# First expert layer, two norms and the q, k, v projections as one stream over groups of 512 tokens, in two-part float32r

## The edit

The phases `f1n`, `f1r`, `f1e` and `ap` become one phase `fr`. In iteration g the engines work on the experts of group g, the first norm and the routing of group g + 1, the second norm and the q and k projections of group g - 1, and the rotation of k, the v projection and the stores of group g - 2; two iterations more drain it. The transposed tokens stay in SBUF. Expert and projection weights and the transposed tokens are split into a float32r copy and the float32r remainder, and each product is three float32r matmuls (`SPLIT`), small parts first. ScalarE writes the copy of the tokens, GpSimd the remainder. Routing is done per group, with a running count of the tokens of each expert; norm, transposes and router stay float32. The expert products have three PSUM buffers instead of four. `qkv_phase` goes; `norm_phase` is no longer called; the second expert layer stays as it was.

```diff
--- before.py
+++ after.py
-def qkv_phase(nc, name, xnT, wts, biases, tables, parts, v_out):
...
+def need(eng, sem, value):
+    if not (isinstance(value, int) and value <= 0):
+        eng.wait_ge(sem, value)
+def front_phase(nc, name, x, x1, weights, biases, consts, tables, parts, v_out):
+    We, Wqk, Wv, Wr = weights
     bqk_in, bv_in = biases
+    ident_in, before_in, order_in = consts
     cos_in, sin_in = tables
+    EP = 2
+    NP = E // EP
+    CHUNKS = TG * NP
+    STEPS = TG * E
+    NB = 3
...
+        weh, wel = sb("weh", [P, NC, E, D], F32R), sb("wel", [P, NC, E, D], F32R)
+        pq_in, pv_in = sb("wqk", [P, NC, 4, P]), sb("wv", [P, NC, D])
+        wqh, wql = sb("wqh", [P, NC, 4, P], F32R), sb("wql", [P, NC, 4, P], F32R)
+        wvh, wvl = sb("wvh", [P, NC, D], F32R), sb("wvl", [P, NC, D], F32R)
...
+        xg = [sb(f"x{u}", [P, TG, D]) for u in range(2)]
+        xn = [sb(f"xn{k}", [P, TG, D]) for k in range(2)]
+        xt = [sb(f"xt{k}", [P, NC, GT]) for k in range(2)]
+        xh = [[sb(f"xh{k}{u}", [P, NC, GT], F32R) for u in range(2 - k)] for k in range(2)]
+        xl = [[sb(f"xl{k}{u}", [P, NC, GT], F32R) for u in range(2 - k)] for k in range(2)]
...
+        pe_s = [ps(f"ps{k}") for k in range(NB)]
+        pT = [ps(f"pT{c}") for c in range(NC)]
+        pq = [ps(f"pq{k}") for k in range(2)]
+        pz = ps("pz")
+        pl, pp = pz[:, 0:TG * E], pz[:, D:D + TG * E]
...
+        SPLIT = [(1, 0), (0, 1), (0, 0)]
...
+        def iterations(eng, body):
+            for g in range(2):
+                body(g, g, 0)
+            with loop(nc, eng, 1, NG // 2 - 1) as it:
+                for u in range(2):
+                    body(it * 2 + u, u, it)
+            for g in range(NG - 2, NG + 2):
+                body(g, g % 2, g // 2)
...
+                def turn(k, n):
+                    need(pe, s_xn[k], n + 1)
+                    if k == 0:
+                        need(pe, s_ev[1], n - 1)
+                        need(pe, s_ev[0], n)
+                    elif isinstance(n, int):
+                        need(pe, s_ev[0], min(n + 2, NG))
+                    else:
+                        pe.wait_ge(s_ev[0], n + 2)
+                    for c in range(NC):
+                        for i in range(TG):
+                            last = pe.transpose(pT[c][:, i * P:(i + 1) * P],
+                                                xn[k][:, i, c * P:(c + 1) * P], ident[:, :])
+                    last.then_inc(s_tr[k], 1)
+                def router(n):
+                    need(pe, s_ev[0], n + 1)
+                    need(pe, s_sel, n)
                     for i in range(TG):
                         for c in range(NC):
+                            last = pe.matmul(pl[:, i * E:(i + 1) * E], xt[0][:, c, i * P:(i + 1) * P], wr[:, c, :],
+                                             start=(c == 0), stop=(c == NC - 1))
+                    last.then_inc(s_lg, 1)
+                def positions(n):
+                    need(pe, s_ch, n + 1)
+                    need(pe, s_rm, n)
+                    pe.matmul(pp, before[:, :], chosen[:, :, :].rearrange("p i e -> p (i e)"), start=True, stop=False)
+                    pe.matmul(pp, ones[:, :], pre[:, :, :].rearrange("p i e -> p (i e)"), start=False, stop=True)\
+                      .then_inc(s_pp, 1)
+                def experts(g, u, i):
+                    if i == 0:
+                        need(pe, s_xl[0], g + 1)
+                    for k in range(NP):
+                        n = i * NP + k
+                        if n == 0:
+                            need(pe, s_ac, g * STEPS)
+                        elif n >= NB:
+                            pe.wait_ge(s_ac, g * STEPS + EP * (n - NB + 1))
+                        for t, (a, b) in enumerate(SPLIT):
+                            for c in range(NC):
+                                last = pe.matmul(pe_s[n % NB][:, :], (xh, xl)[a][0][u][:, c, i * P:(i + 1) * P],
+                                                 (weh, wel)[b][:, c, EP * k:EP * (k + 1), :].rearrange("p e f -> p (e f)"),
+                                                 start=(t == 0 and c == 0), stop=(t == len(SPLIT) - 1 and c == NC - 1))
+                        last.then_inc(s_mm, 1)
+                def rotary(n, w):
+                    if w == 0:
+                        need(pe, s_xl[1], n + 1)
+                        need(pe, s_vc, n)
+                    else:
+                        need(pe, s_qe, n * 2 + 1)
+                    for h in range(2):
+                        for t, (a, b) in enumerate(SPLIT):
+                            for c in range(NC):
+                                last = pe.matmul(pq[h][:, :], (wqh, wql)[b][:, c, 2 * w + h, :], (xh, xl)[a][1][0][:, c, :],
+                                                 start=(t == 0 and c == 0), stop=(t == len(SPLIT) - 1 and c == NC - 1))
+                    last.then_inc(s_qk, 1)
+                def values(n):
+                    need(pe, s_qe, n * 2 + 2)
+                    for i in range(TG):
+                        for t, (a, b) in enumerate(SPLIT):
+                            for c in range(NC):
+                                last = pe.matmul(pq[i // 2][:, (i % 2) * D:(i % 2 + 1) * D],
+                                                 (xh, xl)[a][1][0][:, c, i * P:(i + 1) * P], (wvh, wvl)[b][:, c, :],
+                                                 start=(t == 0 and c == 0), stop=(t == len(SPLIT) - 1 and c == NC - 1))
+                    last.then_inc(s_v, 1)
+                pe.wait_ge(s_c, 4 * DMA)
+                turn(0, 0)
+                router(0)
+                pe.wait_ge(s_wl, 2)
+                positions(0)
+                def body(g, u, it):
+                    if runs(g, 0):
+                        experts(g, u, 0)
+                    if runs(g, -2):
+                        values(g - 2)
+                    if runs(g, 0):
+                        experts(g, u, 1)
+                    if runs(g, -1):
+                        turn(1, g - 1)
+                    if runs(g, 0):
+                        experts(g, u, 2)
+                    if runs(g, 1):
+                        turn(0, g + 1)
+                    if runs(g, -1):
+                        rotary(g - 1, 0)
+                    if runs(g, 1):
+                        router(g + 1)
+                    if runs(g, 0):
+                        experts(g, u, 3)
+                    if runs(g, -1):
+                        rotary(g - 1, 1)
+                    if runs(g, 1):
+                        positions(g + 1)
+                iterations(pe, body)
...
+                def turned(k, n, u):
+                    need(ac, s_tr[k], n + 1)
+                    need(ac, s_xl[k], n)
+                    for c in range(NC):
+                        ac.activation(xt[k][:, c, :], pT[c][:, :], ACT.Copy)
+                    for c in range(NC):
+                        last = ac.activation(xh[k][u][:, c, :], pT[c][:, :], ACT.Copy)
+                    last.then_inc(s_ev[k], 1)
+                def evacuate(n, w):
+                    need(ac, s_qk, n * 2 + (w + 1))
+                    need(ac, s_r, n * 2 + (w - 1))
+                    for h, dst in enumerate((ev, od)):
+                        last = ac.activation(dst[w][:, :], pq[h][:, :], ACT.Identity, bias=bs[:, 2 * w + h:2 * w + h + 1],
+                                             scale=SCALE if w == 0 else 1.0)
+                    last.then_inc(s_qe, 1)
+                def high(n, w):
+                    need(ac, s_r, n * 2 + (w + 1))
+                    need(ac, s_pt[w], n * (4 * DMA))
+                    ac.activation(pt[:, 0, w, :, :], rot[:, :, :], ACT.Copy).then_inc(s_hi, 1)
...
+                take_root(0, 0)
+                ac.wait_ge(s_w, DMA)
+                ac.activation(weh[:, :, :, :].rearrange("p c e f -> p (c e f)"),
+                              pt[:, :, :, :, :].bitcast(F32).rearrange("p n w h t -> p (n w h t)"), ACT.Copy).then_inc(s_wh, 1)
+                turned(0, 0, 0)
+                ac.wait_ge(s_k, 4 * DMA)
+                ac.activation(wqh[:, :, :, :], pq_in[:, :, :, :], ACT.Copy)
+                ac.activation(wvh[:, :, :], pv_in[:, :, :], ACT.Copy).then_inc(s_wh, 1)
+                exponential(0)
                 ac.activation(bs[:, 0:2], bqk[:, 0:2], ACT.Copy, scale=SCALE)
+                ac.activation(bs[:, 2:4], bqk[:, 2:4], ACT.Copy).then_inc(s_wh, 1)
+                ac.wait_ge(s_wh, 3)
+                def body(g, u, it):
+                    if runs(g, -2):
+                        high(g - 2, 0)
+                        evacuate(g - 2, 1)
+                    if runs(g, -1):
+                        take_root(1, g - 1)
+                    if runs(g, 1):
+                        take_root(0, g + 1)
+                    if runs(g, -1):
+                        turned(1, g - 1, 0)
+                    if runs(g, -2):
+                        high(g - 2, 1)
```

(226 more changed lines are left out.)

204 lines of the change are left out of this document (94 added, 110 removed).

## The program it belongs to

```python
def ffn(x, Wr, We):                       # E, K = 8, 2
    C = int(T * K / E * 1.5) + 1          # room of an expert, per batch
    logits = einsum('btd,ed->bte', x, Wr)
    top_vals, top_idx = top_k(logits, K)
    w = softmax(top_vals)
    pos = place of the token among those that chose the same expert before it
    keep = pos < C                        # else this expert adds 0
    return sum over k of w_k * keep_k * (x @ We[top_idx_k])

x = x + 0.5 * ffn(layernorm(x), Wr, We)
h = layernorm(x)
q, k, v = h @ Wq.T + bq, h @ Wk.T + bk, h @ Wv.T + bv   # 16 heads of 16
q, k = rope(q) / 4, rope(k)               # even and odd features, cos and sin
x = x + softmax(q @ k.T) @ v @ Wo.T + bo
x = x + 0.5 * ffn(layernorm(x), Wr, We)
```

## The kernel as it stood

| | |
|---|---|
| median of 3 runs | 6828.85 us (6820.71 to 6829.57) |
| profiled execution | 6809.25 us, span 6807.5 us |
| mean granted clock | 0.971 |
| busy PE, DVE, ACT, POOL | 95%, 88%, 68%, 3% of the span |
| norm, routing, experts, projections end at about | 122, 148, 608, 878 us |

### Profiler output for the unedited kernel

The page is one execution under the profiler, slowest core; times in us unless marked ns, Lnnn a source line. Parts: engine busy times, 40 slices in busy tenths (PEclk is TensorE's granted clock), DMA queues, the critical chain, the costliest instruction groups (busy, mean ns, idle before and its releaser), DMA issues. The chain is left out here.

```text
span 6807.5 us, 155291 instructions
## 1 busy us (share of the span) xinstructions
PE 6477.9 (95%) x52948; PEld 2613.7 (38%) x52948; DVE 5999.6 (88%) x6573; ACT 4610.9 (68%) x8492; POOL 186.0 (3%) x132
## 2 busy tenths in 40 slices
PE   6998749999999999999999999999999999997899
PEld 5444413333333333333333333333333333335444
DVE  5666759999999999999999999999999999955555
ACT  1001206888888888888888888888888888881000
POOL 0001410000000000000000000000000000002000
PEclk9999858999999999999999999999999999998899
DMA  3223731010101010100101010101010100005211
GB/s 125 74 74 113 231 65 18 10 19 10 22 13 19 13 16 13 16 16 13 19 10 19 10 19 13 20 14 18 13 16 13 17 16 13 3 3 170 94 55 52
DMA packets 147663, 252.81 MB, mean 37 GB/s; under 512 B 63936, under 2 KB 89424, under 8 KB 143824
## 3 DMA queue, kind: packets, MB, share of 16 engines
q1 hardware_dynamic: 147152, 245.00, 14.1%
HBM read 142.18 MB, written 102.76 MB: 36 GB/s over the span
## 5 line engine op out<-in xcount | busy, mean ns | idle before, releaser
L1100 DVE TENSOR_REDUCE at_mx<-at_m 128x1 f32<-128x1024 f32 x4096 | 5009.5, 1224 | 144.6 <-PE at_m L974 125.3
L1073 ACT ACTIVATE at_ex<-at_s 128x512 f32<-128x512 f32 x8192 | 4449.7, 595 | 782.9 <-PE at_s L995 200.7
L974 PE MATMUL at_m<-at_k,at_q 48*128 48x512 f32 x8192 | 3007.8, 450 | 62.5 <-DVE at_mx L1100 50.1
L995 PE MATMUL at_s<-at_q,at_k 50*128 50x512 f32 x8192 | 3001.7, 445 | 17.1 <-ACT at_ex L1073 17.1
L1005 PE MATMUL at_po<-at_ex,at_v 128*32 128x256 f32 x32816 | 2627.2, 392 | 50.9 <-POOL at_v L943 50.7
L974 PEld LDWEIGHTS at_m<-at_k,at_q 48*128 48x128 f32 x8192 | 1215.4, 187 | 1771.4 <-DVE at_mx L1100 1685.7
L995 PEld LDWEIGHTS at_s<-at_q,at_k 50*128 50x128 f32 x8192 | 1213.7, 185 | 65.2 <-ACT at_ex L1073 64.6
L1005 PEld LDWEIGHTS at_po<-at_ex,at_v 128*32 128x32 f32 x32816 | 646.3, 108 | 1539.8 <-issue 750.0
L501 PE MATMUL f1e_ps<-f_we,f1e_xt 128*128 128x512 f32 x1024 | 443.6, 594 | 12.3 <-DMA f1e_xt<-normalised 12.3
L501 PE MATMUL f2e_ps<-f_we,f2e_xt 128*128 128x512 f32 x1024 | 442.7, 595 | 12.5 <-DMA f2e_xt<-normalised 12.5
L501 PEld LDWEIGHTS f2e_ps<-f_we,f2e_xt 128*128 128x128 f32 x1024 | 195.6, 191 | 259.7 <-issue 252.8
(11 more groups left out here) (146 smaller groups left out, 1491.4 us busy)
## 6 DMA issues: line engine op xcount, KB each, us to landing
at_q<-q_parts SPq DMA_DIRECT2D x96, 256.0 KB, 5.2
at_k<-k_parts SPq DMA_DIRECT2D x96, 256.0 KB, 6.3
q_parts<-ap_part SPq DMA_DIRECT2D x64, 256.0 KB, 2.8
k_parts<-ap_part SPq DMA_DIRECT2D x64, 256.0 KB, 3.0
attended<-at_o SPq DMA_DIRECT2D x256, 34.0 KB
f1n_x<-in_x SPq DMA_DIRECT2D x16, 512.0 KB, 3.8
normalised<-f1n_n_xt SPq DMA_DIRECT2D x16, 512.0 KB, 2.7
f1e_xt<-normalised SPq DMA_DIRECT2D x16, 512.0 KB, 4.5
```

The costliest lines, as they stand in the source:

```text
L974: ins = pe.matmul(pm[w][:, h * QB:(h + 1) * QB], Q[p][rows, base + i * P:base + (i + 1) * P], K[p][rows, c * CW + h * QB:c * CW + (h + 1) ...
L995: pe.matmul(ps[event(t) % NS][:, :], K[p][rows, j * P:(j + 1) * P], Q[p][rows, sb_ * QU + g * QB:sb_ * QU + (g + 1) * QB], start=True, sto ...
L1073: ac.activation(Ex[QUAD * (j % NX) + 2 * g + 1 - half][:, :], ps[event(t) % NS][:, :], ACT.Exp)\
L1100: ve.tensor_reduce(out=mx[u][:, i, c:c + 1], in_=pm[w][:, :], op=ALU.max, axis=AX.X)\
```

## Timing with the edit

Run time went down by 1.5%.

The kernel after takes 6730.2 us (median, 6718.6 to 6735.2) against 6829.2 us (6820.7 to 6842.9): ratio 0.985, 95% interval 0.983 to 0.987, 99 us less. It was forecast at 6742 us, 6685 to 6805 us.

A forecast was written before the change was run, and what follows sets the result against it. VectorE was to bound the front: 46 us a group, 736 for 16, plus 25 filling and 30 draining, 791 instead of 878. With the rest unchanged, 6829 - 87 = 6742 us, range 6685 to 6805 us.

The forecast's parts named there:

- VectorE sets the pace: In the joined front, VectorE was to bound each group of 512 tokens at 46 us, against 35 us for TensorE.
- meetings with GpSimd: In the front, VectorE operations on SBUF that meet one of GpSimd wait for its end; 3 us a group.
- hand-overs: In the front, waits between engines, with three PSUM buffers for experts and products waiting in turn; 6 us a group.
- Filling 25 us, draining 30 us: At the front's ends: 25 us to fill with the weights' split, 30 us for two draining groups.
- The price of float32r: Matmuls in the front: about 0.2 us each at full clock, 0.6 us a two-part product, against 0.87 us in float32.
- TensorE's total: TensorE's work per group in the front: 20 us experts, 8 projections, about 6 transposes and router, given as 35 us.
- the float32 rate: Counted as removed from the old expert phase: 443.6 us for 512 products of 512 columns, 0.87 us each.
- Attention and what follows stay as they are: Behind the front, no change in time was expected, so the kernel would gain the front's 87 us.

## Afterwards

### Why the prediction was right, and where it was not

The main cause of the 99 us is that four phases became one stream, in which their work overlaps. (The borders between the phases and the way of the tokens through memory went with it; what each is worth alone was not tried.) The four old phases left VectorE idle for 282 of their 878 us (596 us busy). The stream fills these gaps with other groups' work and ends its front at 771 us. The number that shows it: with its experts put back to float32 (and the projections left in float32r) the stream starts attention's first maximum at 807 us, against 925 before the change and 814 after it. So the stream gives 117 us, and float32r in the experts on top of it nothing (7 us later). Float32 projections in the stream were not tried; by an estimate from the traces they would take 2 us more of TensorE a group, which with float32 experts has 4.5 us to spare.

- **"VectorE sets the pace, at 37 us of work, 3 of meetings with GpSimd and 6 of hand-overs, 46 us a group": nearly right.** Measured were 36.2 us busy with the meetings in it, and 7.6 us of gaps, 43.8 us. What operations that meet one of GpSimd last longer than their like adds up to 52 us in the stream, 3.2 us a group, so the meetings were priced right. The work itself was put 4 us too high (37 against 33) and the hand-overs 1.6 us too low, and these two errors cancel in part. The largest gap is the 3.4 us of a group in which VectorE waits for the evicted projection, which itself waits for transpose, copy and the remainder: 50.4 us in all. That VectorE alone paces is too simple: 50 us less work for it made the front only 21 us shorter, and leaving out two of three expert products, 239 us of TensorE's matmuls, made it only 20 us shorter.
- **Filling 25 us, draining 30 us: 32 and 38 measured.** With 701 us for the groups the front is 771 us where 791 was forecast; it gains 107 us, not 87.
- **The price of float32r was right in size and wrong in what it was good for.** A matmul of 512 columns was put at 0.2 us and takes 0.23, so the experts of a group cost 22.4 us instead of the forecast 20, against 27.7 in float32. (TensorE's total was given as 35 us for 20 + 8 + 6; nothing hangs on that one us.) But the prediction counted the float32 rate among the things removed that make the gain. With float32 experts TensorE is busy 638 of 710 us in the stream, so there is room, and the kernel takes 6715 us, no slower than the 6730 of the change.
- **The format where it should have paid.** In the old phases, whose expert phase ran at TensorE's pace, float32r experts shorten the front by 59 us (24.2 us a group, where TensorE and VectorE each wait some 20 us for the other in the whole phase). The kernel still took 6878 us against 6834, because what follows the front got longer: attention by 84 us in the traces, all of it by 103 us between the medians.
- **"Attention and what follows stay as they are": the step that failed.** In the traces attention takes 43 us longer after the change. ScalarE pauses for 2.4 to 4.7 us about once in 640 us or oftener; behind a pause TensorE's granted clock may fall to 1.2 GHz, for 3 to 27 us in the traces of before, of after and of the old phases with float32r experts, and attention then runs at 2.16 us a step instead of 1.23. Before had 21 us of low clock in attention's body, after 102. That is (102 - 21) x 0.43 = 35 us (0.43 is 1 - 1.23/2.16). The clock also rises 26 us later behind attention's start than before, another 11 us by the same factor. Both are estimates; together they come to 46 us, near the 43. But the trace of before had a higher mean granted clock (0.971) than any of 17 timed executions of it (0.969 at most): in the traces all that follows the front gave back 37 us, by the medians about 12. What makes the pauses, and why their number differs, stays open. The place of ScalarE's code can move it: 23 waits without work in ScalarE's program made the old kernel 23 us longer in the median, with the same front; in the new kernel they did nothing.

The forecast total of 6742 us lies 12 us from the measured 6730 in part because two errors cancel, and that part is luck: up to attention's first maximum the gain was 111 us where 87 was forecast, 24 more, and by the medians what follows, which the forecast left unchanged, gave back 12 us.

The Trainium skill's page "SBUF — State Buffer", section "SBUF: two separate sides", calls the pair of ports that VectorE and GpSimd share an exclusive lock, held for the whole instruction by whichever starts first; of VectorE's operations it names those with two inputs in SBUF among the ones concerned. By that rule a small operation waits as long as a large one, and the trace agrees: 2.24 us, behind one of GpSimd that ends with it, for a product of two SBUF tiles on four columns that takes 0.16 us elsewhere.

### What to carry to other kernels

Before pricing a faster matmul format, ask what the engine waits for once the phases overlap: here the stream was worth 117 us of front and the format of the experts nothing. Count the busy time of the engine with the most work over all phases that are to be joined; here that work took 579 us of the 701 in the stream, so gaps added a fifth, and filling and draining another 70 us. And compare the length of the untouched stages in both traces before crediting or blaming the change for the difference in totals; then set each profiled execution beside its timed ones, since here the one of before was 20 us faster than its median, and that alone is 20 of the 43 us which attention seemed to take longer.

### What the runs showed of the hardware

- Attention's untouched code took from 5120.7 to 5204.8 us in the traces of these kernels. The time goes with the stretches of low granted clock in it (21 to 171 us), which mostly begin at a pause of ScalarE; the old kernel alone, unchanged, spread from 6816 to 6866 us.
- Of three streams the one with the busier TensorE had the higher granted clock: 0.99 with float32 experts (busy 90%), 0.95 with three float32r products (83%), 0.80 with one (61%). The front with one product was still the shortest of these three, 20 us below after.
- VectorE's weighted adds, which read one input from PSUM, keep their length beside GpSimd: none of the stream's 512 lasts longer than 0.49 us, also not the five that begin while GpSimd works from 423.33 to 425.85 us. Products of two SBUF tiles waited for it, 2.24 us instead of 0.16.
- float32r matmuls of 512 columns with new weights each follow each other in 0.23 us at full clock. The Trainium skill's page "TensorE: Matmul & The Clock Gate", section "Wait — 56ns, not 53.3ns?", measures 0.216 us from start to start for 512 columns; by the trace it is 8% more here.
